# A graph layer's own product and its normalization: the product from the opening's transposed x by way of DRAM, the groups finished between TensorE's maxima

## The chip, the cores and the metric

One Trainium2 chip, one of its cores. The metric is the device time of one execution in microseconds, the median of the runs shown; the profile is of one execution, with a span (first to last instruction) a little shorter than its time. PE is TensorE, DVE is VectorE, ACT is ScalarE, POOL is GpSimd, SP is SyncE.

## The reference

x has 6250 nodes of 128 features; 206,250 directed edges (src, dst) are sorted by dst and hold each node's loop to itself.

```python
x_i = x[dst]
x_j = x[src]
feat = jnp.concatenate([x_i, x_j - x_i], axis=-1)
msg = feat @ W.T + b
out = jax.ops.segment_max(msg, dst, num_segments=x.shape[0])
out = jnp.where(jnp.isfinite(out), out, 0.0)
return _layernorm(x + out, axis=-1)
```

With W = [W1 W2] a message is x[dst] (W1 - W2)^T + b, which is the same for all edges of a node (the "own product"), plus x[src] W2^T. So the maximum is taken over rows of B = x W2^T, and the own product is added afterwards.

## The kernel before

A node's number is 50 h + l, with h from 0 to 124 on partitions and l from 0 to 49 (a "tile" is one l). Tiles are handled in 13 groups of four (the last has two). B is computed once for all nodes, written to a table in DRAM, and held in SBUF as three bf16 parts.

Opening (to about 110 us). SyncE loads x by chunks; for each group TensorE transposes x (transpose_x), ScalarE copies that to xT (take_xT), TensorE multiplies it by W2^T (project_B), and two further products take the bf16 parts off (take_off). VectorE meanwhile counts where each node's edges begin, and GpSimd gathers the edges' keys.

VectorE then orders each node's edges by source tile, in three pieces of tiles (0 to 7, 8 to 23, 24 to 49). Per node and source tile one edge, the first, goes to TensorE: for a group g and source tile t, pick(n), n = 50 g + t, is three bf16 matmuls of the B parts with a one-hot matrix. ScalarE makes the one-hot from a product of codes (dot(n), then one_hot(n) with Relu). Two picks make a pair; VectorE takes the maximum over 25 pairs per group (gather_max, L1323), 325 in all; the source counts them in `reached`. turn_bits(g, k) transposes the codes' bits of the next group into p_turn behind tiles 40, 43 and 46, and turn_max(g) transposes the maxima into p_M; take_max(g) folds them into M.

The other edges go by gathers. GpSimd issues indirect DMAs of one row per partition, eight to a block, into a ring of four blocks (clear(k) waits until block k - 4 is folded). 71 blocks: 31 static ones (eight rows for one tile l: fold_static), then 14 list blocks (a list over all partitions of edges beyond eight, a running maximum whose history is written to DRAM: fold_list), then five static ones, then seven blocks of "ends" gathered back from the history (50 gathers in all), and 14 static ones. The order is set by STATIC_1, STATIC_2 and WINDOW_AT, which says after how many blocks GpSimd gathers the list's windows (L577), for which it waits for VectorE's make_list (look_i).

VectorE's order is written out by the program that builds the kernel: between() is called between pieces of sorting, of placing tiles and of make_list, and does the next maximum; next_max() folds the next block (serve) when this holds:

```python
while served[0] * BLOCK_TIME + 7 < reached[0] and can_serve():
    serve()
```

with BLOCK_TIME 4.9. So the order depends on counts alone. In the source, 17 blocks are folded and 89 maxima taken when make_list starts, and 65 blocks are folded when the 325th is taken.

The end part begins behind the last maximum. x has been loaded again into x_sb (load_again, L467) behind the last turn_bits, as its place held bits meanwhile. For each group TensorE transposes x in fp32 (turn_x_end, L871), ScalarE copies it (take_xT_end, L712), TensorE adds the bias (L881) and the product with (W1 - W2)^T (L884), and VectorE's finish(g) adds this to M (L1398), makes y = M + x, keeps x where M is not finite (L1402 to L1409), takes the row statistics (L1411, L1414); ScalarE takes the square root (L721), VectorE makes the factors (norm_factors, L1387), ScalarE scales and shifts (L706), and SyncE writes out. In the loop over groups, one block is served ahead of each finish while blocks are left.

SyncE's queue in order: the loads, the table's writes, rest_counts and the rests, one history write behind each list block (L461), the wait for the last turn_bits, the bias, x again, and the outputs.

## Time and profile before

| | us |
|---|---|
| median of 3 runs | 962.34 (962.0 to 966.72) |
| profiled execution, its own time | 960.31 |
| its span | 958.6 |
| busy: PE / DVE / ACT / POOL | 724.3 / 788.1 / 535.0 / 644.0 |

The page has per slice of 24 us the busy share in tenths:

```profile
PE   3740598946868777777779888887899999978474
DVE  5669699998999999997997877778676767777676
ACT  2990366633655535444547665666677777762234
POOL 6377777637777777724777777666677777777700
PEclk9775699987999979998999999999999999995555
```

PEclk is the granted clock in tenths of full speed. Busy GpSimd reads 7 or 8 at most, as a gather's issue takes 0.94 and 0.3 lie between two.

### The profile page before, as it was taken

How to read it: one execution, taken by the hardware profiler on the slowest of the kernel's cores; microseconds unless marked ns; L12 is line 12 of the kernel's file. 1: busy time of each engine (PE TensorE's matmuls, PEld its weight loads, DVE VectorE, ACT ScalarE, POOL GpSimd, SP SyncE). 2: the span in 40 equal slices, each digit the busy share in tenths (PEclk: the TensorE clock that was granted, in tenths of full speed). 3: DMA queues.
4: the chain of work that ended last, by engine and by line, in shares of the span. 5: the costliest groups of instructions: out<-in, count | busy, mean ns of one | idle time of the engine just before them, and what ended most of it. 6: DMA issues, size and time to landing. Idle time of an engine off the chain costs nothing.

```text
span 958.6 us, 11731 instructions
## 1 busy us (share of the span) xinstructions
PE 724.3 (76%) x3193; PEld 354.2 (37%) x3193; DVE 788.1 (82%) x1425; ACT 535.0 (56%) x892; POOL 644.0 (67%) x648
## 2 busy tenths in 40 slices
PE   3740598946868777777779888887899999978474
PEld 3630234313324333333334343432434444455242
DVE  5669699998999999997997877778676767777676
ACT  2990366633655535444547665666677777762234
POOL 6377777637777777724777777666677777777700
PEclk9775699987999979998999999999999999995555
DMA  8631111101111121101111332223211111452212
GB/s 228 194 91 14 38 50 48 48 18 46 47 47 48 48 47 44 39 20 36 47 48 53 97 97 94 88 90 97 85 50 55 51 50 53 126 114 63 74 49 62
DMA packets 33179, 64.47 MB, mean 67 GB/s; under 512 B 11511, under 2 KB 19378, under 8 KB 32847
## 3 DMA queue, kind: packets, MB, share of 16 engines
q0 software_dynamic: 19824, 38.82, 14.9%
q1 hardware_dynamic: 13287, 24.83, 8.7%
q8 instruction: 31, 0.51, 0.2%
q14 instruction: 37, 0.30, 0.1%
HBM read 49.08 MB, written 15.36 MB: 67 GB/s over the span
## 4 chain that ended last, share of the span: by engine, by line
PE 29%; DVE 24%; issue 7%; POOL 3%; ACT 2%; DMA 0%; DVEq 0%; ACTq 0%; POOLq 0%
PE p_pair L831 19%; DVE mid L1323 8%; PE p_dot L817 5%; DVE mid L1269 4%; POOL mid L556 3%; DVE mid L1250 2%; PE p_turn L805 2%; DVE mid L1127 1%; PE p_pair L884 1%; PE p_pair L881 1%; DVE mid L1129 1%; ACT mid L680 1%; DVE mid L1131 1%; DVE mid L1126 1%; DVE order L1211 0%
## 5 line engine op out<-in xcount | busy, mean ns | idle before, releaser
L831 PE MATMUL p_pair<-mid,parts_sb 126*128 126x500 bf16 (+1 forms) x1950 | 520.8, 378 | 115.9 <-DVE mid L1323 106.5
L680 ACT ACTIVATE mid<-p_dot,code_bias 126x500 bf16<-126x500 f32 (+1 forms) x650 | 428.2, 662 | 303.3 <-PE p_dot L817 302.7
L556 POOL DMA_INDIRECT mid<-table,stage x400 | 419.0, 1048 | 149.5 <-issue 116.4
L1323 DVE TENSOR_TENSOR mid<-mid,p_pair 128x1000 f32<-128x1000 f32 (+1 forms) x312 | 359.7, 1153 | 102.1 <-PE p_pair L831 82.3
L831 PEld LDWEIGHTS p_pair<-mid,parts_sb 126*128 126x128 bf16 x1950 | 157.9, 99 | 380.1 <-ACT mid L680 211.9
L817 PE MATMUL p_dot<-mid,code_w 126*126 126x500 bf16 (+3 forms) x650 | 245.1, 377 | 0.0
L556 POOL DMA_INDIRECT mid<-table,list_key x112 | 107.2, 957 | 42.4 <-issue 32.4
L817 PEld LDWEIGHTS p_dot<-mid,code_w 126*126 126x126 bf16 (+1 forms) x650 | 91.5, 141 | 68.5 <-issue 7.2
L543 POOL DMA_INDIRECT keys_sb<-keys_dram,pos_i x50 | 48.0, 960 | 33.8 <-DVE pos_i L1003 19.0
L1250 DVE TENSOR_TENSOR mid<-mid 125x512 f32<-125x512 f32 x100 | 55.6, 556 | 14.6 <-DMA mid<-table,stage 12.8
L1059 DVE TENSOR_TENSOR order<-order 125x256 int16<-125x256 int16 (+2 forms) x126 | 57.1, 453 | 1.8
L556 POOL DMA_INDIRECT mid<-history,end_idx x50 | 48.0, 960 | 15.2 <-issue 15.2
L1060 DVE TENSOR_TENSOR order<-order 125x256 int16<-125x256 int16 (+2 forms) x126 | 53.9, 428 | 0.0
L805 PE MATMUL p_turn<-ident_bf,big 125*126 125x125 bf16 (+1 forms) x126 | 29.5, 357 | 17.5 <-DVE big L1217 17.5
L1269 DVE SCALAR_TENSOR_TENSOR mid<-mid,cap 128x128 f32<-128x128 f32 x112 | 39.4, 352 | 3.5
L881 PE MATMUL p_pair<-big,one_row 1*125 1x512 f32 (+1 forms) x26 | 25.7, 1090 | 20.2 <-ACT big L712 20.2
L672 ACT CAST mid<-p_turn 126x500 bf16<-126x500 f32 (+3 forms) x39 | 21.5, 552 | 34.3 <-PE p_turn L805 34.3
L805 PEld LDWEIGHTS p_turn<-ident_bf,big 125*126 125x126 bf16 (+1 forms) x126 | 31.4, 319 | 22.3 <-DVE big L1217 17.9
L721 ACT ACTIVATE mid<-mid,eps 125x4 f32<-125x4 f32 (+1 forms) x13 | 3.9, 297 | 56.4 <-DVE mid L1414 56.4
L805 PE MATMUL p_turn<-ident_bf,mid 125*126 125x125 bf16 (+1 forms) x24 | 6.0, 386 | 33.9 <-DVE mid L1217 32.6
L884 PEld LDWEIGHTS p_pair<-big 128*125 128x125 f32 x100 | 22.2, 325 | 18.7 <-issue 18.7
L996 DVE TENSOR_SCALAR_CACHE_REDUCE junk_dve<-mid,thr 125x448 int16<-125x448 int16 (+6 forms) x29 | 19.0, 656 | 9.5 <-DMA mid<-dst_pad,start_i 8.5
(236 smaller groups left out, 530.7 us busy)
## 6 DMA issues: line engine op xcount, KB each, us to landing
history<-mid SPq DMA_DIRECT2D x14, 512.0 KB, 2.7
mid<-table,stage POOLq DMA_INDIRECT x400, 2.5
big<-in_x_dram SPq DMA_DIRECT2D x1, 2800.0 KB
out_dram<-M SPq DMA_DIRECT2D x12, 224.0 KB
big<-in_x_dram SPq DMA_DIRECT2D x3, 672.0 KB
table<-M SPq DMA_DIRECT2D x3, 672.0 KB
mid<-table,list_key POOLq DMA_INDIRECT x112, 2.5
mid<-in_dst_dram SPq DMA_DIRECT2D x1, 1078.0 KB
```

The lines of the kernel that those rows point to most:

```text
L543: pool.indirect_dma_start(out=keys_sb[:, l, :], out_offset=None, in_=keys_dram.rearrange("(e a) -> e a", a=1), in_offset=bass.IndirectOffs ...
L556: pool.indirect_dma_start(out=rows[k % RING][:, u, :], out_offset=None, in_=source, in_offset=bass.IndirectOffsetOnAxis(ap=index, axis=0)) ...
L680: act.activation(hot[n % 4][0:CODES, 0:w], p_dot[n % 2][0:CODES, 0:w], ACT.Relu, bias=code_bias[0:CODES, 0:1]).then_inc(s_hot, 1)
L805: mm = pe.matmul(p_turn[0:(t1 - t0) * BITS, (l - l0) * HI:(l - l0 + 1) * HI], bits_bf[h][0:HI, t0:t1, :, l - PIECES[h][0]].rearrange("p t ...
L817: pe.matmul(p_dot[n % 2][0:CODES, 0:w], code_w[0:(t1 - t0) * BITS, t - t0, :], turned[g % 2][k][0:(t1 - t0) * BITS, 0:w], start=True, stop ...
L831: mm = pe.matmul(p_pair[pair % 2][:, t % 2, 0:w], parts[m][0:CODES, LO - 1 - t, :], hot[n % 4][0:CODES, 0:w], start=(m == 0), stop=(m == 2))
L881: pe.matmul(p_pair[0][0:HI, g % 2, 0:(l1 - l0) * D], one_row[0:1, 0:HI], b_row[0:1, 0:(l1 - l0) * D], start=True, stop=False, skip_group_c ...
L1059: mark(dve.tensor_tensor(z0, a0, a1, ALU.max))
L1060: mark(dve.tensor_tensor(z1, a0, a1, ALU.min))
L1250: chain(dve.tensor_tensor(r[:, 0:n, :], r[:, 0:n, :], r[:, n:2 * n, :], ALU.max))
L1269: dve.scalar_tensor_tensor(out=running[j % 2][:, u, :], in0=earlier, scalar=cap[:, c:c + 1], in1=rows[k % RING][:, u, :], op0=ALU.min, op1 ...
L1323: dve.tensor_tensor(a, a, p_pair[pair % 2][:, :, 0:w], ALU.max).then_inc(s_maxed, 1)
```

## The change

The own product is no longer made in the end part. project_own(g) multiplies xT, still there from the opening, by (W1 - W2)^T on top of a bias product, into p_turn. Groups 0 to 4 are done right behind the opening's products; groups 5 to 12 stand in the loop, behind pick of tiles 16 and 28 of groups 0 to 3. ScalarE copies each out (take_own) into one of two buffers, SyncE stores it to a DRAM tensor `own`; all these stores stand in SyncE's queue ahead of rest_counts. make_list waits for all of them, as its tiles lie on xT's and own_out's places. x and own are loaded by group into four slots, on places that are free behind make_list. The finish of a group is cut into three steps (finish_sum, finish_stats, norm_factors), which next_max() takes, one at a time with a gap of four maxima at least, as soon as the group is complete: its maxima taken, its blocks folded. ScalarE's square roots and scalings for them stand between its one-hots. What is not finished at the loop's end is finished behind it. STATIC_2 goes from 36 to 33 (two static blocks between the list and the ends, 17 behind them), WINDOW_AT from 26 to 28. The rest of the function is the same (a path for unsorted input, not taken here, is adapted; the block of VectorE is written ahead of the others, since ScalarE's order now needs `finish_at`).

```diff
-    STATIC_1, STATIC_2 = 31, 36
-    WINDOW_AT = 26
+    STATIC_1, STATIC_2 = 31, 33
+    WINDOW_AT = 28
+    OWN_FIRST = 5
+    OWN_AT = (16, 28)
+    FINISH_SLOTS = 4
+    FINISH_GAP = 4
...
@@ SyncE
+            for g in range(GROUPS):
+                l0, l1 = group_lo(g)
+                sp.wait_ge(s_own_out, g + 1)
+                sp.dma_start(own[:, l0 * D:l1 * D], own_out[g % 2][0:HI, 0:(l1 - l0) * D]).then_inc(s_own[g % 2], 16)
             sp.wait_ge(s_rest_n, 2)
...
-            sp.wait_ge(s_pturn, TURNS * GROUPS)
-            def load_again():
+            for i in range(2):
+                sp.wait_ge(s_own[i], 16 * len(range(i, GROUPS, 2)))
+
+            def load_group(g):
+                l0, l1 = group_lo(g)
+                i = g % FINISH_SLOTS
                 for h0, h1 in HI_SPLIT:
-                    sp.dma_start(x_sb[h0:h1, :, :].rearrange("p l d -> p (l d)"), x_rows[h0:h1, :]
-                                 ).then_inc(s_x_again, 16)
+                    sp.dma_start(x_in[i][h0:h1, 0:l1 - l0, :], x_rows[h0:h1, l0 * D:l1 * D]).then_inc(s_finish_in[i], 16)
+                    sp.dma_start(own_in[i][h0:h1, 0:l1 - l0, :], own[h0:h1, l0 * D:l1 * D]).then_inc(s_finish_in[i], 16)
             def write_out(again):
+                for g in range(FINISH_SLOTS):
+                    load_group(g)
                 for g in range(GROUPS):
                     l0, l1 = group_lo(g)
                     sp.wait_ge(s_normed, again * LO + l1)
                     for h0, h1 in HI_SPLIT:
                         sp.dma_start(out_rows[h0:h1, l0 * D:l1 * D], M[h0:h1, l0:l1, :]).then_inc(s_out, 16)
+                    if g + FINISH_SLOTS < GROUPS:
+                        load_group(g + FINISH_SLOTS)
...
@@ ScalarE
+            def take_own(g):
+                w = (group_lo(g)[1] - group_lo(g)[0]) * D
+                act.wait_ge(s_pown, g + 1)
+                if g >= 2:
+                    act.wait_ge(s_own[g % 2], 16 * (g // 2))
+                act.copy(own_out[g % 2][0:HI, 0:w], p_turn[0:HI, 0:w]).then_inc(s_own_out, 1)
+            act.wait_ge(s_falls, 1)
+            for g in range(OWN_FIRST):
+                take_own(g)
             act.wait_ge(s_code_w, 1)
...
                     one_hot(g * LO + t)
...
+                    if own_at(g, t - 3) is not None:
+                        take_own(own_at(g, t - 3))
+                    n = g * LO + t
+                    if (roots, 1) in finish_at and n >= 2 * finish_at[roots, 1] + 5:
+                        take_std(roots, 0)
+                        roots += 1
+                    elif (normed // GROUP, 2) in finish_at and n >= 2 * finish_at[normed // GROUP, 2] + 5:
+                        scale_and_shift(normed, 0)
+                        normed += 1
...
@@ TensorE
+            def project_own(g):
+                l0, l1 = group_lo(g)
+                if g < OWN_FIRST:
+                    pe.wait_ge(s_own_out, g)
+                for l in range(l0, l1):
+                    out_l = p_turn[0:HI, (l - l0) * D:(l - l0 + 1) * D]
+                    pe.matmul(out_l, one_row[0:1, 0:HI], b_row[0:1, :], start=l == l0, stop=False, skip_group_check=True)
+                    mm = pe.matmul(out_l, xT[:, l, :], wdT, start=False, stop=True, skip_group_check=True)
+                mm.then_inc(s_pown, 1)
+
+            for g in range(OWN_FIRST):
+                project_own(g)
             pe.wait_ge(s_code_mat, 1)
...
+                    if own_at(g, t) is not None:
+                        pe.wait_ge(s_turned, (g + 1) * TURNS)
+                        pe.wait_ge(s_own_out, own_at(g, t))
+                        project_own(own_at(g, t))
                     if n + 2 < GROUPS * LO:
                         dot(n + 2)
...
-            own_part(0)
...
@@ VectorE
             def make_list():
                 dve.wait_ge(s_falls, 1)
+                for i in range(2):
+                    dve.wait_ge(s_own[i], 16 * len(range(i, GROUPS, 2)))
...
+            def can_finish(g):
+                if g == GROUPS:
+                    return False
+                l1 = group_lo(g)[1]
+                last = max(k for k in range(BLOCKS) if not is_list(k) and not is_ends(k) and static_lo(k) < l1)
+                return taken[0] > g and served[0] > max(last, BLOCK_ENDS + (l1 - 1) // SLOTS)
...
+            def finish_step():
+                g = finished[0]
+                finish_at[g, step[0]] = reached[0]
+                if step[0] == 0:
+                    finish_sum(g, 0)
+                elif step[0] == 1:
+                    finish_stats(g, 0)
+                else:
+                    norm_factors(g, 0)
+                    finished[0] += 1
+                step[0] = (step[0] + 1) % 3
...
                 while served[0] * BLOCK_TIME + 7 < reached[0] and can_serve():
                     serve()
+                if reached[0] >= next_finish[0] and can_finish(finished[0]):
+                    finish_step()
+                    next_finish[0] = reached[0] + FINISH_GAP
...
-            dve.wait_ge(s_x_again, 16 * SPLITS)
-            finished = 0
-            while finished < GROUPS:
+            while step[0]:
+                finish_step()
+            summed = finished[0]
+            while summed < GROUPS:
                 if served[0] < BLOCKS:
                     serve()
-                ready = BLOCKS - served[0] <= max(LO - group_lo(finished)[1], 0) and served[0] >= BLOCK_LAST
-                if ready:
-                    dve.wait_ge(s_folded, served[0])
-                    finish(finished, 0)
-                    finished += 1
+                if can_finish(summed):
+                    finish_sum(summed, 0)
+                    if summed > finished[0]:
+                        norm_factors(summed - 1, 0)
+                    finish_stats(summed, 0)
+                    summed += 1
```

finish_sum(g) holds the instructions of the old finish from the sum to the keeping of x, with own_in[g % 4] in place of PSUM and x_in[g % 4] in place of x_sb; finish_stats the statistics.

## Rows read from the trace of the kernel before

**Rows 1.** The page: the span.

```profile
span 958.6 us, 11731 instructions
```

**Rows 2.** Stretch of time: busy us (instructions) by engine, PE clock, DMA share, GB/s.

```profile
750.00:800.00 50.00, 49.53 (x227) 21.79 (x227) 36.45 (x34) 37.10 (x57) 37.35 (x39) 1.00 0.18 52
```

**Rows 3.** Instructions in time, GpSimd: start, length, instruction, idle before <- releaser.

```profile
705.71 0.94 POOL L556 DMA_INDIRECT mid<-history,end_idx  x1 [0.30 <-issue]
...
770.04 0.94 POOL L556 DMA_INDIRECT mid<-table,stage  x1 [1.37 <-DVE M L1240]
...
910.62 0.94 POOL L556 DMA_INDIRECT mid<-table,stage  x1 [0.30 <-issue]
```

**Rows 4.** Instructions in time, VectorE after GpSimd's last gather.

```profile
913.17 1.15 DVE L1250 TENSOR_TENSOR mid<-mid 125x512 f32<-125x512 f32 x2 [3.77 <-DMA mid<-table,stage]
...
915.01 0.69 DVE L1398 TENSOR_TENSOR M<-M,p_pair 125x512 f32<-125x512 f32 x1
```

**Rows 5.** Instructions in time, VectorE in the end part.

```profile
934.01 0.69 DVE L1398 TENSOR_TENSOR M<-M,p_pair 125x512 f32<-125x512 f32 x1 [0.50 <-PE p_pair L884]
...
937.05 0.87 DVE L1411 BATCH_NORM_STATS2 mid<-big 125x6 f32<-125x128 f32 x4
...
937.96 0.38 DVE L1414 BATCH_NORM_AGGREGATE mid<-mid 125x2 f32<-125x6 f32 x4
...
947.60 0.39 DVE L1398 TENSOR_TENSOR M<-M,p_pair 125x256 f32<-125x256 f32 x1
```

**Rows 6.** DMA issues, from the page: KB each, us to landing.

```profile
history<-mid SPq DMA_DIRECT2D x14, 512.0 KB, 2.7
```

**Rows 7.** Instructions in time, SyncE after the last list block.

```profile
684.26 0.32 SPq L461 DMA_DIRECT2D history<-mid  x1
```

**Rows 8.** Instructions in time, VectorE and TensorE around one static block.

```profile
692.74 1.15 DVE L1250 TENSOR_TENSOR mid<-mid 125x512 f32<-125x512 f32 x2
...
694.46 2.42 DVE L1323 TENSOR_TENSOR mid<-mid,p_pair 128x1000 f32<-128x1000 f32 x2
...
695.79 0.79 PE L831 MATMUL p_pair<-mid,parts_sb 126*128 126x500 bf16 x3 [0.49 <-DVE mid L1323]
```

**Rows 9.** Instructions in time, the loop's last tiles.

```profile
863.14 0.92 PE L831 MATMUL p_pair<-mid,parts_sb 126*128 126x250 bf16 x6
```

**Rows 10.** Instructions in time, ScalarE in the end part.

```profile
867.38 1.28 ACT L721 ACT_TABLE_LOAD   x1
...
934.20 1.65 ACT L706 ACTIVATE M<-big,mid 125x128 f32<-125x128 f32 x4
```

**Rows 11.** Instructions in time, opening: fp32 products, the Relu, the codes.

```profile
46.73 1.04 PE L764 MATMUL p_pair<-mid,big 128*125 128x128 f32 x8
...
59.04 2.07 PE L764 MATMUL p_pair<-mid,big 128*125 128x128 f32 x8 [10.24 <-ACT big L622]
...
72.76 0.19 ACT L666 ACTIVATION_READ_ACCUMULATOR mid<-mid 128x1 f32 x1
...
90.17 2.51 DVE L1037 TENSOR_TENSOR code_w<-p_M,turn_mask 126x2268 bf16<-126x2268 f32 x1
```

**Rows 12.** Instructions in time, loop early: TensorE and VectorE.

```profile
139.84 0.80 PE L831 MATMUL p_pair<-mid,parts_sb 126*128 126x500 bf16 x3
...
141.22 1.18 DVE L1323 TENSOR_TENSOR mid<-mid,p_pair 128x1000 f32<-128x1000 f32 x1
```

**Rows 13.** Instructions in time, VectorE at the start of the list work.

```profile
334.12 1.19 DVE L1323 TENSOR_TENSOR mid<-mid,p_pair 128x1000 f32<-128x1000 f32 x1
...
338.94 0.15 DVE L1103 CAST chunk<-chunk_i 128x1 f32<-128x1 int32 x1
```

**Rows 14.** Groups of instructions, GpSimd, 200:300, then 865:912: busy, mean ns.

```profile
L556 POOL DMA_INDIRECT mid<-table,stage x68 | 75.3, 1107 | 37.3 <-issue 19.5 <-DVE stage L1087 16.9 <-DVE M L1256 0.9
...
L556 POOL DMA_INDIRECT mid<-table,stage x37 | 35.6, 962 | 11.3 <-issue 11.0 <-DVE M L1254 0.3
```

**Rows 15.** Instructions in time, GpSimd at the window look-up.

```profile
439.25 0.94 POOL L577 DMA_INDIRECT mid<-rests,look_i  x1 [23.28 <-DVE look_i L1156]
```

1008 lines of the change are left out of this document (496 added, 512 removed).

## The prediction

> **What bounds the kernel now.** The base is the profiled execution: span 958.6 us [rows 1], 960.31 us as timed, 2.0 us below the median of 962.34. I read the page first, then the chain of waits from its end, then the stretches, then instructions in time around each edit.
>
> The order of time shows three regimes. Until about 450 VectorE is the bound: it sorts keys, places tiles and makes the list between TensorE's maxima. From there to the last tile at 864.1 [rows 9] TensorE is (49.5 of 50 us, VectorE 36.5 [rows 2]). After that GpSimd's gathers bound the kernel until they end, and then the last groups' finish. GpSimd started its first history gather at 705.71, its first static block behind the history blocks at 770.04, and its last gather at 910.62 [rows 3]: 50 + 112 gathers, one each 1.27 us. At 770.04 it last waited for a fold; from then on it was never waiting for anybody. VectorE's fold of the last block waits for that gather's landing, 913.17 [rows 4]. Everything after it is finish work: six groups one behind the other, their sums waiting for TensorE's fp32 product (0.50 at 934.01 [rows 5]), and the last (two tiles) begins at 947.60. So from 913.17 there are 45.4 us to the end, and 11.0 of them belong to group 12.
>
> **What the change does, counted through the code.** VectorE's order is fixed by the count of maxima ("reached"): block k is folded when reached passes 4.9k + 7, so 65 of 71 blocks are folded inside the loop in both kernels. Group 0 may finish once 48 blocks are folded, at reached 238; with three steps a group and a gap of four that gives 22 steps before 325: sums of groups 0 to 7, groups 0 to 6 complete. Behind the loop groups 8, 9, 10, 11 each follow one more folded block (66 to 69), and only group 12 needs the last one.
>
> **Part A, the end.** Behind the last landing stand now: the fold (913.17 to 915.01 [rows 4], 1.9) and group 12's chain (947.60 to 958.6, 11.0 [rows 1, 5]; its sum from SBUF instead of PSUM and its shifts keep their place). 12.9 instead of 45.4: **-32.5**. This holds if VectorE has caught up by then. Behind the loop it has five folds (1.9 each), four finishes and the rest of group 7: 3.04 from a sum to its statistics and 1.3 for these [rows 5], so 9.5 + 17.4 + 1.7 = 28.6. The loop end is 865 plus part C plus what the finishing costs the loop. A pause of VectorE between maxima costs TensorE less than its length: one static block pauses it for 1.72 (692.74 to 694.46) and TensorE waits 0.49 [rows 8], so a sum (some 2.85 without the shifts) costs 1.6, and when it meets a fold up to 1.3 more; in the last group, with half as many columns, some 2.0. Eight sums: 17. The statistics and coinciding steps: 3. ScalarE: a table load of 1.28 once, and 28 normalizing activations at 0.41 (1.65 for four [rows 10]) into an engine that is 37.1 of 50 busy [rows 2]; half of them meet its short gap and cost 0.25: 4. So 24. Loop end 865 + 24 + 10.5 = 900, VectorE free at 928, before the last landing worked out below (935.7): 7 us of cover. Without it, each us comes out at the end. Bounds of this cost to the loop: 5 (only the sums' excess at a third) to 45 (every pause and activation in full).
>
> A rule of the Trainium skill weighed here (ScalarE: Activation LUTs, section "Table sets: the hidden batching unit"): batch activations by table set, as a change of set is a load; but relu, copy and identity are in every set. By the first half each of the seven square roots between the relus would cost two loads; by the second one load serves. The trace has the load of 1.28 ahead of the first square root and none when copies and identities alternate with square roots; relu after a square root it does not show.
>
> **Part B, the history gathers.** With STATIC_2 at 33 only two static blocks stand between the list and the history blocks, not five. Block 47 is now the first history block, and it needs the last list block (44) written. Before, the ring of four had to wait for fold 47 ahead of it, so the history write was hidden. Now it is the bound: SyncE issues that write at 684.26 [rows 7], it lands 2.7 later [rows 6], GpSimd starts at about 687.2. From there it has 186 gathers (50 history, 136 static) at 1.266 (705.71 to 910.62, the 1.1 waited taken off, over 161 steps [rows 3]): the last starts at 687.2 + 185 x 1.266 = 921.4, against 910.62. **+10.8**, and 1 for folds that come later because the loop is slower: +12. Bounds: +4 (the ring alone with the two-gather block three blocks earlier) to +18 (loop at its dear end, so that the ring holds GpSimd again and again). The moved window look-up gives nothing: GpSimd sits idle 23.28 us there [rows 15] and now puts two blocks into it, but the folds hold it in the ring of four afterwards as they still do at 770.04 [rows 3].
>
> A second rule (SBUF — State Buffer, "Who interferes with whom"): VectorE's tensor_scalar in a two-port mode locks GpSimd out of descriptor generation. The change moves two of these per group beside gathers that now decide the time. The rows: beside finish work a gather took 962 ns on average, beside the dense sorting 1107 [rows 14]. By the rows of the end part nothing is added; by the rule's full weight it is the third rival below.
>
> **Part C, the early costs.** All of this hits VectorE's chain, which passes on to the last list block one for one.
> 1. Opening. Five projections, each followed by ScalarE's copy, now stand ahead of the code transposition, and the first copy waits for ScalarE's Relu, which ends at 72.95 [rows 11]. A projection is four bias products and four 128x128 fp32 products; four of the latter took 1.04 at the high and 2.07 at the low clock [rows 11], the bias ones stream as many columns, so 2.1 or 4.1, with the copy and hand-over 2.9 or 4.9. Chain to 84.5 (high) or 93 (low); VectorE wants the codes at 90.17 [rows 11]. 0 to 3, taken **+1**.
> 2. Eight projections in groups 0 to 3 behind tiles 16 and 28, 2.1 each and 0.2 for ScalarE's copy. At 140 TensorE's pair is finished at 140.64 and VectorE takes it at 141.22 [rows 12]: a lead of 0.6. A projection behind tile 16 falls beside a block's fold and is hidden in three of four cases; behind tile 28 it costs 1.7 in groups 0 and 1 and about 0.6 later, when VectorE's own pieces are longer: **+5.5**. Bounds 0 and 17 (2.1 each in full).
> 3. make_list now waits for the store of own group 12. Its projection stands behind tile 28 of group 3, which TensorE may start after maximum 87 (begun 334.12, ended 335.3 [rows 13]); with two picks, its own 1.1 and a dot between, copy by ScalarE behind tile 31 at 339.8, store landing 2.7 later: 342.7. VectorE would go on at 338.94 [rows 13]. **+4**; bounds 0 and 6.
> Together +10.5. The stores (3.2 MB), the loads by group and SyncE's queue cost nothing: SyncE has only these between 684 and the first output, and engines of the DMA are 18% busy [rows 2].
>
> **Sum.** 958.6 - 32.5 + 12 + 10.5 = 948.6; with the 1.7 around the span 950.3; on the scale of the median 952.3. I say **952**.
>
> **Rivals.**
> 1. The start is hidden: TensorE's lead and the DMA cover the projections and the list's wait; part C is 2 and part B 11. Then 943. For it: TensorE was idle for half of 200 to 450. Against: in the lockstep near 140 there is no room. 0.17.
> 2. The start is dear: projections in full (17), codes late by 3, so C is 22 or the loop end passes the cover by 10: some 962, no change. 0.14.
> 3. Slower: GpSimd's gathers suffer from VectorE's denser work. 186 gathers; at 1107 instead of 962 [rows 14] that is +27, so 979; half of it 965. It decides from 0.055 us a gather on (10 over 186). Against: the 37 gathers of the end part ran beside four finishes. 0.07, with a price of 15, so 967.
> 4. Slower: tables are reloaded at each square root in the loop: 7 x 2 x 1.28 = 18 more for the loop, past the cover of 7, so 963 and 968 with the ring held up. 0.05.
> 5. TensorE's clock falls to its low level behind fp32 projections; a few us each for a pair of tiles at twice the time: 972. 0.05.
>
> **Chances.** The forecast's case 0.52 (947 to 957). What a measurement can tell from no change is 0.5%, so 957.5 to 967.2. Faster: 0.50 + 0.17 + 0.02 = 0.69; same: rivals 2 and half of 4, 0.16; slower 0.15. Range 942 to 966.
>
> **What would show it.** The first history gather near 698 (687 + C) instead of 705.71, starting on a DMA's release; gathers without a pause until 932; the last fold's landing near 936 and 13 us behind it; no TensorE work in the end. L1103's counterpart waiting 4 us for a DMA. TensorE's last tile near 900. Wrong if the end shows VectorE busy without gaps between 900 and the end (then the loop was the bound), if gathers average over 1.02 us after 700, or if the list work starts within 2 us of 338.94.

## The result, and the profile after

The changed kernel takes 987.6 us (median of 4 runs, 986.0 to 990.3), the kernel before 963.6 in the same runs: 1.025 times as long (95% interval 1.022 to 1.028). I had said 952, 942 to 966. The profiled execution has a span of 986.3 us.

Four single rows tell most of it. The first is from the timeline of VectorE, the second of GpSimd, the others again of VectorE; the columns are start, duration, engine, line, operation, tiles and shapes, and in brackets the idle time before it with what ended it.

```profile
102.85 2.52 DVE L536 TENSOR_TENSOR code_w<-p_M,turn_mask 126x2268 bf16<-126x2268 f32 x1 [11.62 <-PE p_M L1422]
...
732.24 0.94 POOL L1158 DMA_INDIRECT mid<-history,end_idx  x1 [18.62 <-DMA history<-mid]
...
963.95 1.15 DVE L751 TENSOR_TENSOR mid<-mid 125x512 f32<-125x512 f32 x2 [1.05 <-DMA mid<-table,stage]
...
973.94 1.15 DVE L751 TENSOR_TENSOR mid<-mid 125x512 f32<-125x512 f32 x2 [8.18 <-DMA mid<-table,stage]
```

The codes, made at 90.17 before [rows 11], are made at 102.85. The first history gather starts at 732.24 on the landing of the last history write; before, the gathers were under way at 705.71 without such a wait [rows 3]. The last fold stands at 973.94 and not at 913.17 [rows 4], and VectorE had been idle for 8.18 us before it. From there to the end are 12.4 us, where 45.4 had been: the end part did what was predicted. What stood before it came 60.8 us later.

Where those 60.8 come from is read at three points. The page of tile `history` (operation, count, duration, first and last start) gives the last history write, which before was issued at 684.26 [rows 7]:

```profile
L1059 SPq DMA_DIRECT2D history<-mid x14: 319/320/320, 577.3 to 728.5; - x14
```

That is 44.2 us later: all of the early part. From there to the first history gather is the wait for the landing (3.8), and then 186 gathers. The ends of VectorE's maxima (312 rows; ScalarE copies the first pair of each of the 13 groups), counted on the timeline, run behind those of the kernel before by 13 us at the first, 29 at the 52nd, 41 at the 102nd and 44 at the 202nd. So all but 3 us of the delay arises in the opening and in groups 0 to 3, just where the projections stand. Two stretches of TensorE, one of the opening and one from group 0:

```profile
72.25 0.79 PE L1415 MATMUL p_turn<-b_row,one_row 1*125 1x128 f32 x2
72.97 0.79 PE L1416 MATMUL p_turn<-big 128*125 128x128 f32 x2
...
139.77 0.48 PE L1415 MATMUL p_turn<-b_row,one_row 1*125 1x128 f32 x2
140.18 0.48 PE L1416 MATMUL p_turn<-big 128*125 128x128 f32 x2
...
142.96 0.38 PE L1448 MATMUL p_dot<-mid,code_w 126*126 126x500 bf16 x1
```

One product, bias (L1415) or x (L1416), is recorded as two. From start to start a product takes 0.41 us at the high clock and 0.72 at the low one. The four x 128-column products that I had priced it by took 1.04 and 2.07 together, 0.26 and 0.52 each [rows 11]. A projection of eight products is thus 3.2 us (139.77 to 142.96) and not 2.1, and 5.8 in the opening, not 4.1. Nor does the clock hold. In the next projection it falls in the middle, and the picks behind it pay:

```profile
156.83 0.48 PE L1416 MATMUL p_turn<-big 128*125 128x128 f32 x2
157.24 0.78 PE L1415 MATMUL p_turn<-b_row,one_row 1*125 1x128 f32 x2
157.96 0.79 PE L1416 MATMUL p_turn<-big 128*125 128x128 f32 x2
158.54 0.62 PE L1448 MATMUL p_dot<-mid,code_w 126*126 126x500 bf16 x1
158.96 1.46 PE L1462 MATMUL p_pair<-mid,parts_sb 126*128 126x500 bf16 x3
```

A set of three picks takes 1.46 here and 0.79 to 0.81 at the high clock. make_list's wait for the own product is there too, and as long as predicted:

```profile
380.10 0.15 DVE L604 CAST chunk<-chunk_i 128x1 f32<-128x1 int32 x1 [3.99 <-DMA own<-mid]
```

### The profile page after: what moved, and what is told of

Its sections match the earlier page's. It is cut to its first block, busy times and chain, and to the rows that moved or that the text cites. A ratio compares the mean times of both kernels' runs of the same rounds, so it can differ in the third digit from the quotient of the medians.

```text
span 986.3 us, 11845 instructions
## 1 busy us (share of the span) xinstructions
PE 730.6 (74%) x3217; PEld 359.5 (36%) x3217; DVE 790.3 (80%) x1426; ACT 532.0 (54%) x892; POOL 645.2 (65%) x648
## 4 chain that ended last, share of the span: by engine, by line
DVE 37%; PE 34%; issue 10%; POOL 4%; ACT 2%; DMA 1%; DVEq 0%; ACTq 0%; POOLq 0%
PE p_pair L1462 23%; DVE mid L825 12%; PE p_dot L1448 6%; DVE mid L751 4%; POOL mid L1158 4%; DVE mid L770 4%; PE p_turn L1436 2%; DVE order L559 2%; DVE order L558 2%; PE p_turn L1416 1%; PE p_turn L1415 1%; DVE mid L630 1%; DVE mid L628 1%; DVE mid L632 1%; ACT mid L1282 1%
## 5 line engine op out<-in xcount | busy, mean ns | idle before, releaser
L1462 PE MATMUL p_pair<-mid,parts_sb 126*128 126x500 bf16 (+1 forms) x1950 | 528.6, 382 | 134.5 <-DVE mid L825 120.5
L1462 PEld LDWEIGHTS p_pair<-mid,parts_sb 126*128 126x128 bf16 x1950 | 160.8, 100 | 402.6 <-ACT mid L1282 208.2
L1448 PE MATMUL p_dot<-mid,code_w 126*126 126x500 bf16 (+3 forms) x650 | 247.8, 382 | 0.0
L1158 POOL DMA_INDIRECT mid<-history,end_idx x50 | 49.6, 992 | 33.6 <-DMA history<-mid 18.6
L1415 PE MATMUL p_turn<-b_row,one_row 1*125 1x128 f32 x100 | 31.0, 399 | 2.8 <-ACT mid L1297 2.8
L1416 PE MATMUL p_turn<-big 128*125 128x128 f32 x100 | 31.7, 409 | 0.0
L1415 PEld LDWEIGHTS p_turn<-b_row,one_row 1*125 1x125 f32 x100 | 19.0, 237 | 13.7 <-issue 7.4
```

Of the source, the lines that this page charges most:

```text
L1158: pool.indirect_dma_start(out=rows[k % RING][:, u, :], out_offset=None, in_=source, in_offset=bass.IndirectOffsetOnAxis(ap=index, axis=0)) ...
L1415: pe.matmul(out_l, one_row[0:1, 0:HI], b_row[0:1, :], start=l == l0, stop=False, skip_group_check=True)
L1448: pe.matmul(p_dot[n % 2][0:CODES, 0:w], code_w[0:(t1 - t0) * BITS, t - t0, :], turned[g % 2][k][0:(t1 - t0) * BITS, 0:w], start=True, stop ...
L1462: mm = pe.matmul(p_pair[pair % 2][:, t % 2, 0:w], parts[m][0:CODES, LO - 1 - t, :], hot[n % 4][0:CODES, 0:w], start=(m == 0), stop=(m == 2))
```

## The experiments

Times are medians; ratios are to the kernel before, run beside each group of experiments, with a median of 963.3 to 966.6 us. Theory A and rival B are each time those of the expectation printed above the result. Theory: the projections' real price makes the loss. Rivals: their place, the stores and copies around them, the block order, the finishing in the loop.

### One part of the change at a time

The block order alone, on the kernel before (s4_before_33):

```diff
-    STATIC_1, STATIC_2 = 31, 36
-    WINDOW_AT = 26
+    STATIC_1, STATIC_2 = 31, 33
+    WINDOW_AT = 28
```

> The kernel before with only the two numbers of the block order changed (static blocks end at 33 and not at 36, the window's look-up at block 28 and not 26); no projection is moved and all finishing stays behind the loop. Theory A (the history store is the bound once two static blocks and not five stand ahead of the history blocks): the first history gather starts 3 to 4 us behind the store's issue, near 688, and from there 186 gathers at 1.27 us end 10 to 12 us later than in the kernel before: the time is 971 to 976. Rival B (GpSimd makes it up in the end, where it stands in the ring of four and waits for folds anyway): the time is within 3 us of the kernel before.

978.1 us, ratio 1.0144 (1.0115 to 1.0174): +14.1. Theory A, 2 us above its range. GpSimd's list of waits (in all, times, longest) has the new one:

```profile
POOL mid L556 <- DMA history<-mid: 18.4, 1, 18.4
```

The write was issued at 691.6 and the first history gather started at 695.0; the last block of gathers starts 18.9 us later than before, of which 7 are there by the time of the write (2 of them already at the first maximum). From the write's issue to the last maximum it is also 6 us longer (186.8 against 180.6), which I had not seen coming. Where the 7 ahead of the write come from stays open.

Everything of the change but the products (s3_no_product): each projection is one bf16 product with zeros, so the own product and the bias are missing.

```diff
-                for l in range(l0, l1):
-                    out_l = p_turn[0:HI, (l - l0) * D:(l - l0 + 1) * D]
-                    pe.matmul(out_l, one_row[0:1, 0:HI], b_row[0:1, :], start=l == l0, ...)
-                    mm = pe.matmul(out_l, xT[:, l, :], wdT, start=False, stop=True, ...)
+                mm = pe.matmul(p_turn[0:HI, 0:(l1 - l0) * D], zeros[0:HI, 0:HI], parts[0][0:HI, l0:l1, :]..., ...)
```

> The changed kernel with its own product left out: each of the thirteen projections is one bf16 product of up to 512 columns with a matrix of zeros (so x times the difference of the weights and the bias are missing from the output); ScalarE's copies, the stores, the loads back and the finishing all stay. Theory A (the projections' time on TensorE makes most of the 44 us by which the early part is late): the last list block's history store is issued between 686 and 696, against 684.3 before and 728.5 in the changed kernel, and the time is 945 to 956, since what the loop pays for the finishing and the last landing behind the history store stay. Rival B (the early delay comes from the stores, the copies on ScalarE, or from the list's wait for the own stores and what collides behind it): the store is issued later than 705 and the time is above 965.

951.6 us, ratio 0.9887 (0.9846 to 0.9928). The last history write is issued at 689.2, 4.9 us later than before, so copies, stores, loads and the list's wait together hardly count: theory A. Beside one another this gives the change in three steps: 964.0, +14.1 by the block order, -26.5 by the end part with its path through DRAM, and, with the changed kernel at 1.0248 times 964.0 = 987.9, +36 by the projections.

### What makes a projection dear

Bias products first, then x products (s2_grouped):

```diff
-                for l in range(l0, l1):
-                    out_l = ...
-                    pe.matmul(out_l, one_row[0:1, 0:HI], b_row[0:1, :], ...)
-                    mm = pe.matmul(out_l, xT[:, l, :], wdT, ...)
+                for l in range(l0, l1):
+                    pe.matmul(p_turn[...], one_row[0:1, 0:HI], b_row[0:1, :], ...)
+                for l in range(l0, l1):
+                    mm = pe.matmul(p_turn[...], xT[:, l, :], wdT, ...)
```

> The changed kernel, but a projection issues its (up to four) one-row bias products first and then its x products, where they alternated. Same products, same sums. Theory A (alternation costs): four 128-column fp32 products in a row took 0.26 us each at the high clock and 0.52 at the low one, and in the alternating projections each took 0.41 and 0.72; so in the grouped form a projection takes 2.1 us and not 3.3 (high), 4.1 and not 5.8 (low). The opening is then 8 us shorter, each of the eight projections in the loop 1.2 us, of which some 8 us in all are passed on: the time is near 972 to 978. Rival B (an fp32 product of 128 columns into its own start and stop costs 0.41 here whatever stands beside it): projections keep 3.3 and 5.8 us and the time is within 3 us of 987.6.

966.0 us, ratio 1.0019 (0.9998 to 1.0040): 21.6 us given back by an order alone, more than the 10 to 16 expected: theory A. The clock, too, fell in one projection of the loop and not in three. Each kind stands in one row now:

```profile
131.55 1.13 PE L1414 MATMUL p_turn<-b_row,one_row 1*125 1x128 f32 x8
132.62 1.14 PE L1417 MATMUL p_turn<-big 128*125 128x128 f32 x8
133.59 0.38 PE L1450 MATMUL p_dot<-mid,code_w 126*126 126x500 bf16 x1
```

Eight products in 2.04 us, and only one change of kind. The first row reads as three distances of 0.22 and one of 0.41, the one to the first x product. Is it the alternation, or the wait of an x product for the columns just written? In s6_staggered an x product never follows its own bias product:

```diff
+                bias(l0)
+                for l in range(l0, l1):
+                    if l + 1 < l1:
+                        bias(l + 1)
+                    mm = pe.matmul(p_turn[...], xT[:, l, :], wdT, ...)
```

> The changed kernel with the products of a projection in the order bias 0, bias 1, x 0, bias 2, x 1, bias 3, x 2, x 3: kinds still alternate (five changes of kind instead of seven in each), but no x product follows the bias product onto whose columns it adds. Theory A (the alternation itself costs: 0.41 us a product at the high clock where the kind changes and 0.26 where it does not): a projection of four tiles takes 2.7 to 3.0 us at the high clock. Rival B (the wait is for the columns just written): no x product follows its own bias product, and a projection takes 2.1 us.

979.5 us (a single time). A projection takes 2.81 us (137.33 to 140.14). Where the kind changes the next product starts 0.41 later, and the first two, of one kind, take 0.63 = 0.22 + 0.41. So each change costs 0.19, whatever columns were written last. Theory A:

```profile
137.33 0.70 PE L1414 MATMUL p_turn<-b_row,one_row 1*125 1x128 f32 x4
137.96 0.48 PE L1421 MATMUL p_turn<-big 128*125 128x128 f32 x2
138.37 0.48 PE L1414 MATMUL p_turn<-b_row,one_row 1*125 1x128 f32 x2
```

What in the alternation? The kinds differ in the rows of their weights, and with them of the data that stream, 1 against 128. In s7_full_rows both have 128:

```diff
-                    pe.matmul(out_l, one_row[0:1, 0:HI], b_row[0:1, :], ...)
+                    pe.matmul(out_l, ident[:, 0:HI], wdT, ...)
```

> The changed kernel with each bias product, which has one row of weights, replaced by an fp32 product with 128 rows (identity by the difference of the weights), so that the bias is missing and rows of the weights are added instead; the order alternates as in the changed kernel. Theory A (what costs is the change between weights of one row and of 128 rows): products take 0.26 us at the high clock and 0.52 at the low one and a projection 2.1 and 4.1 us. Rival B (what costs is that two products with different weights or moving data alternate, or that the second adds to what the first has just written): products keep 0.41 and 0.72 us and a projection 3.3 and 5.8.

956.7 us (a single time). Products alternate at 0.22 us, as within a series of one kind, and a projection takes 1.75. Theory A, with a smaller figure than it named: the durations of 1.04 in [rows 11] hold the last product's end too. In s12_full_bias that is done with the right bias: weights whose first row is ones and the other 127 zero, the bias in every partition.

```diff
-        one_row = sb("one_row", [1, P])
-        b_row = sb("b_row", [1, D])
+        one_row = sb("one_row", [P, P])
+        b_row = sb("b_row", [P, D])
...
-                    pe.matmul(out_l, one_row[0:1, 0:HI], b_row[0:1, :], ...)
+                    pe.matmul(out_l, one_row[:, 0:HI], b_row[:, :], ...)
```

> The changed kernel with one thing altered: the bias product has 128 rows of weights (first row of ones, the others zero) instead of one. Order and places of all products stay: they alternate, five projections ahead of the codes, eight between tiles. The whole is computed. Theory A (the change between weights of one row and of 128 rows is what made a projection 3.3 and 5.8 us; at 1.9 they cost what had been predicted for them): a projection takes 1.8 to 2.0 us in the loop, the history store is issued near 697 and not 728.5, the time is 954 to 960. Rival B (the output with the bias needs more than that, or the gain of the kernel with replaced bias products came from its data): above 965.

957.4 us, ratio 0.9922 (0.9895 to 0.9950): theory A. The changed kernel, with 127 rows of zeros more, beats the kernel before. It is 5.8 us above the kernel with hardly any projection (s3), 3.4 by the ratios, and the other 30 or so of the 36 were the one-row products. Whether it is the rows of the weights or of the streamed data that must not change, and why a change costs time, no run separates: the two went together.

```profile
128.70 0.38 PE L1416 MATMUL p_turn<-b_row,one_row 128*125 128x128 f32 x2
128.92 0.38 PE L1417 MATMUL p_turn<-big 128*125 128x128 f32 x2
129.14 0.38 PE L1416 MATMUL p_turn<-b_row,one_row 128*125 128x128 f32 x2
```

How much is passed on grows faster than the length. Against s3's maxima, the eight projections of the loop delay by:

```
projection, high clock   delay from the first to the 102nd maximum, each of eight
1.75 us (s7, s12)        6.0 and 5.4: 0.7
2.04 us (s2)             9.8: 1.2
2.81 us (s6)             20.9: 2.6
3.19 us (changed)        25.6: 3.2
```

Of a short projection about 1 us is hidden, of a long one next to nothing. The clock, too, falls more often in the longer ones (in three of the eight in the changed kernel and in s6, one in s2, none in s7 and s12): TensorE's granted clock from 120 to 200 is 0.92 in the changed kernel and 1.00 in s2, s7 and s12. What each of the two adds is not separated.

### Where the projections stand

The code transposition ahead of the five projections (s1_codes_first):

```diff
-            for g in range(OWN_FIRST):
-                project_own(g)
             pe.wait_ge(s_code_mat, 1)
             pe.transpose(p_M[0:CODES, 0:CODES], ...).then_inc(s_code_turned, 1)
+            for g in range(OWN_FIRST):
+                project_own(g)
```

> The changed kernel with one thing moved: TensorE transposes the code matrix ahead of the five opening projections of the own product, not behind them. The whole is computed. Theory A (the opening's price): the five projections took 5.8 us each at the low clock and stand in the chain that VectorE's codes wait for; with them behind, the codes are made near 90 us and not at 102.9, and bits are turned as soon as the own copies let TensorE go. If that delay is passed on one for one, the first maximum comes 10 to 13 us earlier than at 129.1, the last list block's history store is issued near 717 and not 728.5, and the time is near 976. Rival B (the delay is only moved: what waits for TensorE behind the projections, the turning of the bits at 116.6, stays where it is, since TensorE must do the same work before it): the first maximum within 3 us of 129.1 and the time within 3 us of 987.6.

979.9 us (974.9 to 983.4), ratio 1.0186 (1.0155 to 1.0217): 6 us lower by the ratios. In the profiled execution the first maximum comes 11.3 us earlier, as in theory A, and the history store is issued at 713.7, 14.8 earlier; but that execution was the fastest of four. Between A and B by time, A by the trace.

All projections in TensorE's idle stretches (s5_placed): grouped, codes first, seven in the opening, six ahead of the turning of group 2's bits.

```diff
-    OWN_FIRST = 5
-    OWN_AT = (16, 28)
+    OWN_FIRST = 7
+    OWN_AT = (1, TURN_AT[0])
...
+                    for i in own_at(g, t):
+                        pe.wait_ge(s_turned, (g + 1) * TURNS)
+                        pe.wait_ge(s_own_out, i)
+                        project_own(i)
                     for k, at in enumerate(TURN_AT):
                         if t == at and g + 1 < GROUPS:
                             turn_bits(g + 1, k)
```

> The changed kernel with the projections grouped (bias products first, then x products), the code matrix transposed ahead of them, seven projections in the opening and the other six in one stretch behind tile 40 of group 1, ahead of the turning of group 2's bits, where TensorE sat idle for 17.5 us in the kernel before and in the changed one; none is left between tiles. The whole is computed. Theory A (the projections cost because they stood where TensorE was the one waited for; in its idle stretches they cost nothing): seven take 70.8 to 104.5 and delay the first bits by about 1 us, six take 6 x 2.8 = 17 us of the idle 17.5; the last list block's history store is then issued at 687 to 693, as in the kernel whose projections are one cheap product each (689.2), and the time is 950 to 958. Rival B (part of the delay is not TensorE's place but the work itself: the clock falls behind long fp32 stretches and stays low in the tiles that follow): the store is issued behind 698 and the time is 962 or more.

953.6 us, ratio 0.9869 (0.9819 to 0.9918), theory A: as low as s3, whose projections are next to nothing. The history store is issued at 692.0. The six cost more than the 17 us reckoned, as the clock fell after the second and a projection then took 4.0, and the bits were turned at 229.41:

```profile
209.18 1.10 PE L1411 MATMUL p_turn<-b_row,one_row 1*125 1x128 f32 x8 [0.77 <-ACT mid L1294]
210.21 1.14 PE L1414 MATMUL p_turn<-big 128*125 128x128 f32 x8
212.12 2.04 PE L1411 MATMUL p_turn<-b_row,one_row 1*125 1x128 f32 x8 [0.77 <-ACT mid L1294]
214.08 2.07 PE L1414 MATMUL p_turn<-big 128*125 128x128 f32 x8
...
229.41 1.17 PE L1435 MATMUL p_turn<-ident_bf,big 125*126 125x125 bf16 x4 [0.55 <-ACT mid L1294]
```

The 6 us by which the maxima were behind those of s3 there had mostly gone again by the 182nd (2.2), which fits that VectorE's own work sets the pace behind it.

### The block order, with the projections out of the way

s9_placed_36 is s5 with `STATIC_2 = 36`, `WINDOW_AT = 26`; s10_placed_34 is s5 with `STATIC_2 = 34`; s11_full_34 is s10 with full-row bias products.

> The same kernel with the block order of the kernel before (static blocks end at 36, the window's look-up at block 26). Theory A (the early history gathers of the change cost 11 us, because GpSimd waits 18 us for the history store, and finishing in the loop doesn't need them): no wait for the history store, GpSimd's last gather near 915 and not 924 to 928, one group fewer is finished inside the loop, and VectorE is done with it before the last landing: the time is 938 to 945. Rival B (finishing starts later and VectorE reaches the end with more groups open, so that it and not GpSimd is the bound): last gather near 915 but the end 20 us and more behind it, the time 948 or more.

> The kernel with all projections placed (s5) with static blocks up to 34 instead of 33 ahead of the late list blocks: one block of eight more for GpSimd before it waits for the history store. Theory A (its wait for that store, 18.7 us, falls by a block's 10 us and all behind it comes 10 us earlier, while folds don't hold the ring yet): the last landing is near 928 to 930 and the time 941 to 945. Rival B (the folds hold the ring of four, as with 36, where GpSimd waited 9 us for them behind block 56): the time is 947 to 953.

> The same (static blocks up to 34), with the bias product's weights and data padded to 128 rows (first row of ones, the others zero; the bias read into every partition). Theory A (the full-row product is 0.22 us instead of 0.26, and it matters nowhere now that the projections stand in idle stretches): within 3 us of the kernel with one-row bias products. Rival B (with one-row weights the clock falls to its low level in the opening, with full rows it stays high, and the opening is 2 us and more shorter): 2 to 6 us faster.

949.7 (ratio 0.9814, 0.9765 to 0.9863), 952.0 (0.9883, 0.9841 to 0.9926) and 948.0 (0.9823, 0.9790 to 0.9857) beside 0.9869 for s5. The wait for the history store falls to 7.3 us with 34 and is gone with 36, but the time hardly follows. In s9 the last gather starts at 937.4 (in the profiled execution, 954.6 and the slowest of the four), where the expectation had it near 915; so it is neither theory as told. Part of the gain was eaten by the folds, which finishing in the loop makes late, so that the ring of four holds GpSimd: in s9 for 9.0 us, in s10, as its rival B has it, by two waits that s5 does not have (the kernel before has one of 1.4).

```profile
POOL mid L1155 <- DVE M L738: 8.2, 2, 7.1
```

s11 is 4 us below s10 by the medians, with overlapping intervals. Both profiled spans are 948.5, in s10 of the fastest execution and in s11 of the slowest, and the maxima of the two agree to 0.3 us from the 214th on. Nor is the opening shorter, as rival B wants: the first maximum is at 118.2 in s11 and 116.0 in s10. So by the traces the bias's form hardly matters where the projections are hidden, as theory A says; by the times up to 4 us stay open.

### What the place inside the loop is worth

All finishing behind the loop, on s5 (s8_finish_behind):

```diff
-                if reached[0] >= next_finish[0] and can_finish(finished[0]):
-                    finish_step()
-                    next_finish[0] = reached[0] + FINISH_GAP
```

> The kernel with all projections placed in TensorE's idle stretches (s5), but no step of the finishing inside the loop: all thirteen groups are summed and normalized behind it, still from the small buffers and from SBUF. Theory A (finishing in the loop costs the loop 22 to 25 us and each gather 0.03 us, by VectorE's denser work): the loop's last maximum is reached near 872 and not at 895.9, the static gathers behind 700 take 0.96 us on average and not 0.997, the last landing comes 5 to 7 us earlier than at 938.4; VectorE then has thirteen finishes of 4.4 us and six folds of 1.9 before it, from 872 to about 941, and the time is 948 to 955: as long as with the finishing in the loop. Rival B (the gain of the change is the finishing's place inside the loop): VectorE reaches the last fold 20 us or more after its landing and the time is 962 or more. Rival C (the gathers are slower because of the loads and stores of finishing, not of VectorE's work): they stay at 0.99 until these transfers end.

982.4 us, ratio 1.0180 (1.0145 to 1.0214): rival B by its time, though VectorE did not come late to the last fold but waited 3.94 us for its landing. What the place costs was there, in part: from the history store to the last maximum s5 takes 205.6 us and s8 187.8, so 17.8 for the finishing; and the static gathers from 770 to 885, with no finishing in that stretch in s8 (first group) and with it in s5 (second; count, busy, mean ns):

```profile
L1152 POOL DMA_INDIRECT mid<-table,stage x92 | 88.5, 962 | 28.0 <-issue 27.7 <-DVE M L752 0.3
```

```profile
L1155 POOL DMA_INDIRECT mid<-table,stage x90 | 88.6, 984 | 27.4 <-issue 27.4
```

But my 941 for VectorE's work was wrong, and VectorE's rows at the end of s8 show why:

```profile
929.74 1.15 DVE L748 TENSOR_TENSOR mid<-mid 125x512 f32<-125x512 f32 x2 [4.00 <-DMA mid<-table,stage]
...
940.04 1.15 DVE L748 TENSOR_TENSOR mid<-mid 125x512 f32<-125x512 f32 x2 [3.94 <-DMA mid<-table,stage]
...
941.95 0.69 DVE L845 TENSOR_TENSOR M<-M,big 125x512 f32<-125x512 f32 x1
946.32 0.66 DVE L845 TENSOR_TENSOR M<-M,big 125x512 f32<-125x512 f32 x1
```

The program finishes one group for each fold, then waits 4 us for the next landing, with groups in hand that could be finished. Eight of the thirteen stand behind the last fold by that order. The kernel before has the same loop, and waited 12.8 us in it. So two runs let up to two groups be finished behind each fold: s13_two_behind on s8, and s14_before_two on the kernel before, with nothing of the change in it. This is s14's edit; s13's puts the same two rounds around its own `can_finish`:

```diff
-                ready = BLOCKS - served[0] <= max(LO - group_lo(finished)[1], 0) and served[0] >= BLOCK_LAST
-                if ready:
+                for _ in range(2):
+                    if finished == GROUPS:
+                        break
+                    ready = BLOCKS - served[0] <= max(LO - group_lo(finished)[1], 0) and served[0] >= BLOCK_LAST
+                    if not ready:
+                        break
                     dve.wait_ge(s_folded, served[0])
                     finish(finished, 0)
                     finished += 1
```

> The kernel with all projections placed and all finishing behind the loop (s8), but VectorE may finish two groups behind each fold there, where it finished one and then waited 3.9 us for the next landing. Theory A (in s8 seven groups stood behind the last landing at 940 by the order of the program, not for want of VectorE's time; its idle time was some 24 us): these 24 us hold five more groups, the last fold is followed by one or two, and the time is 957 to 963, 20 us or more below s8, and 5 to 10 above the kernel that finishes inside the loop (s5), which is what the place inside the loop is worth. Rival B (the finishes between folds hold up the folds and so the gathers, and the last landing moves later by as much): within 5 us of s8's 982.

> The kernel before with that one edit alone: up to two groups finished behind each fold behind the loop, where it was one. Nothing of the change is in it (own product by TensorE in the finish, sums from PSUM). Theory A (six groups stood behind the last landing at 913.2 because one group was finished for each fold; VectorE idled 1.7 + 3.7 + 3.6 + 3.8 us for landings in that stretch): two more groups come ahead of the last landing, the end comes 11 to 14 us earlier, and the time is 950 to 954, as much below the kernel before as the change had been predicted to be. Rival B (TensorE's fp32 product for the next group and the normalizing limit the pace of the finishes, not VectorE's order): within 4 us of the kernel before.

s13: 962.8 us, ratio 0.9989 (0.9966 to 1.0012), 20 us below s8, theory A. s14: 945.7 us, ratio 0.9819 (0.9789 to 0.9849), 17.6 us below the kernel before: theory A, with rather more than the 11 to 14 expected. Its end:

```profile
921.58 1.12 DVE L1250 TENSOR_TENSOR mid<-mid 125x512 f32<-125x512 f32 x2
...
923.38 0.69 DVE L1398 TENSOR_TENSOR M<-M,p_pair 125x512 f32<-125x512 f32 x1
927.65 0.65 DVE L1398 TENSOR_TENSOR M<-M,p_pair 125x512 f32<-125x512 f32 x1
931.86 0.39 DVE L1398 TENSOR_TENSOR M<-M,p_pair 125x256 f32<-125x256 f32 x1
```

Three groups behind the last fold and not six, 4.3 us each, and no wait for a landing in front. The fold itself comes 8.4 us later than in [rows 4], as VectorE is now the one that is late; by this trace more of the tail is to be had only by taking work away from VectorE there.

That is what finishing in the loop is good for, in measure. s15_late_285 and s16_late_265 put together projections in the idle stretches, full-row bias, the old block order, two groups behind each fold, and finishing in the loop only from the 285th or 265th maximum on (`next_finish` starts at that number).

> A version put together from what the runs showed: projections placed in TensorE's idle stretches, with full-row bias products; the block order of the kernel before (36, look-up at 26); finishing in the loop only from the 285th maximum on (three groups, and a fourth summed), and up to two groups behind each fold afterwards. Theory A (only the last groups need a place in the loop, and finishing later than block 57's fold doesn't hold GpSimd's ring): GpSimd doesn't wait for folds behind block 56, the loop ends near 881, last landing near 922 to 926, VectorE needs 1.9 for each of six folds and 4.4 for each of ten groups, from 881 to 936, and the time is 940 to 946. Rival B (folds come late by finishing all the same and the ring holds GpSimd): last landing behind 932 and the time 948 or more.

> The same with finishing in the loop from the 265th maximum on (five groups). Theory A: the loop pays 4 us more, behind it two groups fewer stand (8.7), the last landing near 926 decides together with VectorE's order: 938 to 944, 1 to 4 us below the version that starts at 285. Rival B (each group in the loop also slows the gathers and the folds): 0 to 5 us above it.

944.2 us (0.9793, 0.9756 to 0.9831) and 940.9 (0.9760, 0.9715 to 0.9804), theory A in both by the time, though the two intervals overlap. Folds do still hold GpSimd here, by waits of up to 3.1 us, which theory A had ruled out. s16's last folds:

```profile
919.52 1.12 DVE L749 TENSOR_TENSOR mid<-mid 125x512 f32<-125x512 f32 x2
924.45 1.15 DVE L749 TENSOR_TENSOR mid<-mid 125x512 f32<-125x512 f32 x2 [3.15 <-DMA mid<-table,stage]
926.36 0.43 DVE L846 TENSOR_TENSOR M<-M,big 125x256 f32<-125x256 f32 x1
```

The last fold is at 924.45, 11.3 us later than in [rows 4], with only the last, half group behind it. This is the fastest kernel of the study, 23.6 us below the kernel before. It has the edit of s14 in it, which gave 17.6 alone; the ratios of the two, 0.9760 and 0.9819, have overlapping intervals, so that the whole change adds anything to that one edit (6 us by the medians) is not shown for certain.

## Why the prediction was wrong, point by point

- **Part A, the end** (-32.5). Right in what it says: 12.4 us behind the last landing and not 45.4, no TensorE work in it, VectorE in time (idle 8.18 before the last fold). s3 against s4 gives -26.5 for all of it with its costs in the loop and on the path of own; with the list's 4 us my sum for the same was -28.5. The loop's cost of finishing, taken as 24, measured 17.8, and 6 more came from the block order. But I took the six groups behind the landing as the price of having the finishing there. They were the price of one finish for each fold, and s14 gets 17.6 of the 28.5 by that edit alone.
- **Part B, the history gathers** (+12). Right in mechanism: the first history gather waits 18.6 us for the landing. The step costs 14.1 by itself, near the 12, but in s4's trace 7 of 18.9 us arise ahead of the write, where I had nothing.
- **Part C, item 1, the opening** (+1). Wrong: 13 at the first maximum. I gave the chain an end of 93 at the low clock with 4.1 us a projection; with 5.8 it ends at 102.4, and the codes are made at 102.85.
- **Part C, item 2, the projections in the loop** (+5.5, bounds 0 to 17). This is the step that failed, and its bound with it: 25.6 were passed on. The term mis-sized is the price of the bias product. I had written that the bias ones "stream as many columns" and so cost as much; the row I took was of products that all have 128 rows of weights. With such weights the sum was right: s7 and s12, whose projections take 1.75 us, pass on 5.4 to 6.0 us for all eight, and their first maxima come 0.1 and 2.0 us later than before. The change with this one form repaired (s12) measures 957.4, inside the range I had given.
- **Part C, item 3, make_list** (+4). The wait is 3.99 us.
- **Rival 2** (the start is dear, 962) had the right place, at half the size (22 us for part C, where 44.2 came). **Rival 5** (the clock) was named at 0.05 and did happen; it is not separable from the longer projections here, since it was seen mostly with them. **Rival 3**: from the first history gather to the last one gather took 1.292 us and not 1.266, so they slowed by 0.026 us, half of the 0.055 it needed to decide. **Rival 4**: no; the profile has two table loads in all (1.28 each), one in the opening and one ahead of the first square root, with relu, identity and square root alternating behind it. The Trainium skill (ScalarE: Activation LUTs, "Table sets: the hidden batching unit") says that relu, copy and identity are in every set; the trace agrees.
- The sum as it came: 958.6 - 32.5 - 0.5 (the end: 12.4, not 12.9) + 60.8 = 986.4. Of the 60.8 the early part is 44.2, the history gathers that wait for the store 10.8, its landing 0.9 more than taken (3.8 and not 2.9), and slower gathers most of the rest (185 steps, 4.8).

The Trainium skill (TensorE: Matmul & The Clock Gate, "LDWEIGHTS (loading the stationary operand)") says that loading few rows takes as long as loading 128. The trace agrees for the load by itself: 0.29 us is recorded for either kind in the alternating projection, and 0.30 where all have 128 rows. The distance from one product to the next is another matter, 0.41 against 0.22 us. Whoever prices by the load or by the columns alone gets the 2.1 us that I got.

## What to carry to other kernels

Price a new instruction by a row that has its rows, its columns and its neighbour. If there is none, let the bound reach over a factor, above all where all of its cost lands on the engine that is waited for. Give a small bias product full rows of zeros sooner than alternate one-row and full weights, where TensorE is the engine waited for; in this kernel that was worth 30 us. Before work is moved off a tail, look whether the engine in the tail waits with work in hand: here one edit of the program's order was worth 17.6 us, and the large change, repaired and with that edit in it, 23.6.

## What the runs showed of the hardware that I had not expected

- fp32 products of 128 columns at the high clock, from start to start: 0.22 us where the weights' rows stay the same (all one or all 128, whether or not the matrix changes), 0.41 where they change between one and 128. At the low clock 0.43 and 0.72. A change between 98 and 126 rows costs nothing that shows: from 167 us on in the changed kernel, where the bf16 code product has 98 rows and the picks 126, the picks start 0.22 and 0.29 us behind it, and 0.21 and 0.30 where both have 126.
- The granted clock went with the form of the products. From 70 to 80 us TensorE's busy time is nearly the same in three kernels, 8.8, 8.3 and 8.1 of 10 us, and the clock 0.59 of full speed with alternating one-row products, 0.55 with grouped ones and 0.83 with full rows. In the changed kernel the products begin at the high clock (0.41 us apart) and go to the low one (0.72) behind the second; in s12 they begin at the low one (0.43) and are at the high one (0.22) from the second projection on. From 80 to 90 it is 0.50 with 9.0 us busy against 0.90 with 4.3. Tables by stretch (us, busy and count, clock, share of the DMA, GB/s), the changed kernel first, then s2, then s12:

```profile
70.00:80.00 10.00, 8.77 (x27) 0.59 0.34 68
80.00:90.00 10.00, 8.97 (x26) 0.50 0.25 51
...
120.00:200.00 80.00, 75.05 (x318) 0.92 0.19 49
```

```profile
70.00:80.00 10.00, 8.31 (x34) 0.55 0.34 75
```

```profile
70.00:80.00 10.00, 8.09 (x51) 0.83 0.38 88
80.00:90.00 10.00, 4.28 (x35) 0.90 0.39 107
...
120.00:200.00 80.00, 74.65 (x371) 1.00 0.19 52
```

Why it fell in the one and not in the other no run here separates.
- Gathers beside finishing in the loop are 2 to 3% slower (984 against 962 ns, s5 and s8). VectorE's work and the share of the DMA both rise in that stretch (82.1 to 95.2 us busy of 115, and 0.20 to 0.32). The other traces speak against the DMA: from 790 to 865 the mean gather takes 948 to 967 ns in the five kernels without such finishing, and the share is 0.20 in two of them and 0.39 to 0.41 in three (the kernel before, s4 and s14, at 955, 950 and 961); in the thirteen with it the mean is 975 to 999 at 0.26 to 0.33. VectorE is busy for 54 to 58 us of the 75 in the five and 60 to 64 in the thirteen. The kernel before in that stretch, GpSimd's gathers and VectorE's busy time:

```profile
L556 POOL DMA_INDIRECT mid<-table,stage x60 | 57.3, 955 | 18.3 <-issue 17.7 <-DVE M L1254 0.6
```

```profile
790.00:865.00 75.00, 57.62 (x84) 1.00 0.39 96
```

Whether VectorE's work does it, or what ScalarE has to do for the finishing, no run separates.
